# Cross attentions: the 257th key's part of the weighted sum formed for four sequences at once

**Profiler page.** One profiled execution on the slowest core, in us unless ns is written; L12 is line 12 of the kernel. 1 busy time (PEld: TensorE's weight loads), 2 busy tenths in 40 slices (PEclk: granted clock), 3 DMA queues, 4 the chain that ended last, 5 costly groups with the idle time before them and its releaser, 6 DMA issues.

```text
span 1213.4 us, 33086 instructions
## 1 busy us (share of the span) xinstructions
PE 1056.7 (87%) x13752; PEld 826.7 (68%) x13753; DVE 629.1 (52%) x1294; ACT 466.9 (38%) x1348; POOL 235.6 (19%) x513
## 2 busy tenths in 40 slices
PE   7999999987988789998799999998999968634993
PEld 5777777766767566666477777777788746524993
DVE  3677777645676623232377777764434345542441
ACT  2555555555665401111265555553223223330110
POOL 1211111130222120000132111110000020043544
PEclk9999999998997869999799999999999968766997
DMA  7111111089302211012521111114300043002222
GB/s 203 38 38 44 37 37 38 27 205 374 100 3 72 54 48 35 26 35 60 189 59 36 46 36 38 37 28 146 135 2 2 2 158 122 4 17 83 47 48 26
DMA packets 56474, 82.75 MB, mean 68 GB/s; under 512 B 9476, under 2 KB 38047, under 8 KB 56048
## 3 DMA queue, kind: packets, MB, share of 16 engines
q1 hardware_dynamic: 49760, 69.20, 18.8%
q0 software_dynamic: 6576, 11.54, 3.9%
HBM read 69.19 MB, written 13.44 MB: 68 GB/s over the span
## 4 chain that ended last, share of the span: by engine, by line
PE 77%; DVE 7%; issue 6%; POOL 3%; ACT 3%; DMA 3%; DVEq 0%; POOLq 0%; SPq 0%; ACTq 0%
PE bank L404 10%; PE bank L416 9%; PE bank L440 5%; PE bank L1824 5%; PE bank L1534 5%; PE bank L1552 4%; PE bank L476 4%; PE bank L430 3%; PE bank L2556 3%; PE bank L471 3%; PE bank L2567 2%; PE bank L1829 2%; PE bank L1882 2%; PE bank L963 1%; PE bank L371 1%
## 5 line engine op out<-in xcount | busy, mean ns | idle before, releaser
L549 ACT ACTIVATE big<-bank,softmax_max 128x257 f32<-128x257 f32 x256 | 120.2, 482 | 110.6 <-DVE softmax_max L632 110.6
L404 PE MATMUL bank<-big,xw 128*128 128x256 f32 x512 | 141.2, 400 | 0.5 <-DMA big<-in_ctxT 0.5
L416 PE MATMUL bank<-xw,big 128*128 128x256 f32 x512 | 121.4, 380 | 0.0
L638 DVE COPY big<-bank 128x512 f32<-128x512 f32 x128 | 88.4, 691 | 50.7 <-PE bank L440 50.7
L404 PEld LDWEIGHTS bank<-big,xw 128*128 128x128 f32 x512 | 89.5, 194 | 32.3 <-issue 24.0
L416 PEld LDWEIGHTS bank<-xw,big 128*128 128x128 f32 x512 | 93.0, 191 | 11.0
L325 POOL TENSOR_TENSOR big<-big,consts 128x32 f32<-128x32 f32 x64 | 18.5, 289 | 361.7 <-DVE big L653 361.7
L440 PE MATMUL bank<-consts,big 128*128 128x128 f32 x512 | 80.4, 280 | 1.4 <-DVE big L638 1.2
L653 DVE TENSOR_TENSOR big<-big,softmax_inverse 128x1028 f32<-128x1028 f32 x64 | 78.7, 1229 | 2.2
L632 DVE TENSOR_REDUCE softmax_max<-bank 128x4 f32<-128x1028 f32 x64 | 78.0, 1218 | 2.1 <-PE bank L430 2.1
L440 PEld LDWEIGHTS bank<-consts,big 128*128 128x128 f32 x512 | 58.5, 140 | 28.2 <-DVE big L638 20.8
(11 more groups left out here) (325 smaller groups left out, 1993.0 us busy)
## 6 DMA issues: line engine op xcount, KB each, us to landing
big<-in_ctxT SPq DMA_DIRECT2D x64, 257.0 KB, 2.8
big<-in_L_ffn_w SPq DMA_DIRECT2D x16, 1024.0 KB, 17.7
big<-in_L_ffn_w1T SPq DMA_DIRECT2D x8, 1024.0 KB, 12.9
big<-in_L_ffn_w2T SPq DMA_DIRECT2D x8, 1024.0 KB, 12.3
work<-row_slots SPq DMA_DIRECT2D x16, 162.5 KB, 2.4
row_slots<-zeros POOLq DMA_DIRECT2D x2, 1280.0 KB, 18.9
big<-in_L_attn_Wkv SPq DMA_DIRECT2D x1, 2048.0 KB, 11.4
scratch_in<-zeros POOLq DMA_DIRECT2D x2, 960.0 KB, 8.5
```

The costliest lines, as they stand in the source:

```text
L404: t = eng.matmul(bank_k[:, m], wk[:, k, m * P:(m + 1) * P], ctxT[b % 2][:, k, 0:2 * P], start=k == 0, stop=k == DK - 1)
L416: t = eng.matmul(bank_v[:, c], ctxT[b % 2][:, k, c * P:(c + 1) * P], wv[:, k], start=k == 0, stop=k == DK - 1)
L549: t = eng.activation(probs[b % 2][:, r], bank_s[:, r], ACT.Exp, bias=neg_max[:, b % 2, r:r + 1], accum_out=row_sum[:, b % 2, r:r + 1])
L638: eng.tensor_copy(probsT[:, c], bank_pT).then_inc(pT_ready, 1)
```

**Timings so far.**

| | us |
|---|---|
| median of 3 runs | 1211.85 (1211.34 to 1219.3) |
| the profiled execution | 1215.03, span 1213.4 |
| TensorE busy (PE) | 1056.7 (87%), weight loads 826.7 |
| VectorE busy (DVE) | 629.1 (52%) |
| ScalarE busy (ACT) | 466.9 (38%) |
| GpSimd busy (POOL) | 235.6 (19%) |
| chain of waits, share by engine | PE 77%, DVE 7%, issue 6%, POOL 3%, ACT 3%, DMA 3% |

**Computes.**

```python
# x: (32, 32, 256), ctx: (32, 257, 256); 16 heads of 16 features
def xattn(query, ctx, Wq, bq, Wk, bk, Wv, bv, Wo, bo):
    Q = heads(query @ Wq + bq)
    K, V = heads(ctx @ Wk + bk), heads(ctx @ Wv + bv)
    scores = einsum('bhqd,bhkd->bhqk', Q, K) / sqrt(16)
    attn = softmax(scores, axis=-1)
    out = einsum('bhqk,bhkd->bhqd', attn, V)      # sum over 257 keys
    return out.transpose(0, 2, 1, 3).reshape(B, NQ, 256) @ Wo + bo
x = x + xattn(layernorm(x), ctx, ...)
```

**Change tried.** The last key's part is no longer made per sequence inside `weigh`. POOL writes the last key's probabilities of four sequences side by side (zlast), one product per tile of four sequences (`fold_last`, 64 columns) brings them to 32 rows, DVE writes them masked by sequence (`last_out`, 32x256), and `last_parts` makes the tile's last-key part by eight products of 32 rows by 128 columns in the bank of the output projection. DVE adds it to the tile's features (`add_last`, 128x256) once the four sequences' sums are there, and `output` waits for that. The output projection, the statistics that follow it and their reciprocal roots move two iterations later. The table vlast is made with four products instead of eight and covers 128 partitions; the masks it needs are built on POOL once, by nine small operations.

```diff
-for _name, _n in (("ident", P), ("qmask", HPG), ("scaled_qmask", HPG), ("vmask", HPG), ("fold", SEQ), ("own_batch", SEQS * 8),
+for _name, _n in (("ident", P), ("qmask", HPG), ("scaled_qmask", HPG), ("vmask", HPG), ("fold", SEQ),
...
@@ -100,6 +100,7 @@
         rstd = sb("rstd", [P, TILES])
         minus_half = sb("minus_half", [P, TILES])
         parity = sb("parity", [P, 2])
+        last_masks = sb("last_masks", [P, 2 + 2 + 16 + 8 + 4 + 8 + 2 * SEQ])
...
         x_loaded = [sem(f"x_loaded{i}") for i in range(2)]
-        parity_ready = sem("parity_ready")
+        parity_ready = sem("parity_and_masks_ready")
+        MASKS = 2 + 9
...
-            (ctx_a, ctx_b, kt_a, kt_b, v_all, p_a, p_b, probsT, qbd_a, qbd_b, z_a, z_b, zt_a, zt_b, last_ctx, klast,
+            (ctx_a, ctx_b, kt_a, kt_b, v_all, p_a, p_b, probsT, qbd_a, qbd_b, z_a, z_b, zlastT, last_ctx, klast,
              last_rep, vlast, odd_a, odd_b, norm_a, norm_b) = carve(
                 big, [DK * CTX] * 4 + [3 * 2 * D] + [GROUPS * CTX] * 2 + [2 * GROUPS * P] + [DK * 2 * SEQ] * 2
-                + [32] * 2 + [P] * 2 + [DK * SEQS] * 2 + [DK * P, 4 * D] + [DK * SEQ] * 2 + [D] * 2)
+                + [32] * 2 + [2 * P] + [DK * SEQS] * 2 + [DK * D, 2 * D] + [DK * SEQ] * 2 + [D] * 2)
...
-            zlast = [z_a, z_b]
-            zlastT = [zt_a, zt_b]
+            zlast = [t.rearrange("p (a s r) -> p a s r", a=2, s=4) for t in (z_a, z_b)]
+            zlastT = zlastT.rearrange("p (m s q) -> p m s q", m=DK, s=4)
             last_ctx, klast = (t.rearrange("p (k s) -> p k s", k=DK) for t in (last_ctx, klast))
-            last_rep = last_rep.rearrange("p (k s i) -> p k s i", k=DK, i=GROUPS)
-            vlast = vlast.rearrange("p (s h n) -> p s h n", s=4, h=PAIRS)
+            last_rep = last_rep.rearrange("p (k n) -> p k n", k=DK)
+            vlast = vlast.rearrange("p (u n) -> p u n", u=2)
+            row_half, half_rows, pair_sums, four_sums, own_seq, own_heads, half_fold = carve(
+                last_masks, [2, 2, 16, 8, 4, 8, 2 * SEQ])
...
             pT_done = signal("xattn_pT_done", 2 * SEQS)
-            zT_done = signal("xattn_zT_done", SEQS)
+            zT_done = signal("xattn_zT_done", TILES)
             pT_ready = signal("xattn_pT_ready", 2 * SEQS)
-            zT_ready = signal("xattn_zT_ready", SEQS)
+            zT_ready = signal("xattn_zT_ready", TILES)
             pv_done = signal("xattn_pv_done", SEQS)
             odd_ready = signal("xattn_odd_ready", SEQS)
             oT_ready = signal("xattn_oT_ready", SEQS)
-            proj_done = signal("xattn_proj_done", TILES)
+            proj_done = signal("xattn_last_and_proj_done", 2 * TILES)
+            last_added = signal("xattn_last_added", TILES)
             xbias_ready = signal("xattn_xbias_ready", TILES)
             x_done = signal("xattn_x_done", TILES)
...
             def tile_after(b):
+                return (b - 7) // 4 if b >= 7 and (b - 7) % 4 == 0 else None
+
+            def fold_at(b):
+                return b // 4 - 1 if b >= 4 and b % 4 == 0 else None
+
+            def last_at(b):
                 return (b - 5) // 4 if b >= 5 and (b - 5) % 4 == 0 else None
...
-            bank_zT = bank[0:32, O_BANK, 256:384]
+            bank_zT = bank[:, O_BANK, 256:256 + DK * SEQ]
...
                 def spread_last(b):
                     eng.wait_ge(weights_ready, since(weights_ready) + b + 1)
-                    if b > 1:
-                        eng.wait_ge(zT_done, since(zT_done) + b - 1)
+                    t, own = divmod(b, 4)
+                    if own == 0 and t > 1:
+                        eng.wait_ge(zT_done, since(zT_done) + t - 1)
                     eng.tensor_tensor(
-                        zlast[b % 2].rearrange("p (i g) -> p i g", g=GROUPS),
-                        probs[b % 2][:, :, CTX - 1].unsqueeze(1).broadcast_to([P, 8, GROUPS]),
-                        const("own_batch")[:, 8 * b:8 * b + 8].unsqueeze(2).broadcast_to([P, 8, GROUPS]),
+                        zlast[t % 2][:, :, own],
+                        probs[b % 2][:, :, CTX - 1].unsqueeze(1).broadcast_to([P, 2, GROUPS]),
+                        row_half.unsqueeze(2).broadcast_to([P, 2, GROUPS]),
                         ALU.mult).then_inc(z_ready, 1)
+
+                def build_masks():
+                    made = Chain(eng, parity_ready, 2)
+                    vm, fold = const("vmask"), const("fold")
+                    for i in range(2):
+                        eng.tensor_tensor(half_rows[:, i:i + 1], vm[:, 2 * i:2 * i + 1], vm[:, 2 * i + 1:2 * i + 2],
+                                          ALU.add).then_inc(parity_ready, 1)
+                        eng.tensor_tensor(row_half[:, i:i + 1], vm[:, i:i + 1], vm[:, i + 2:i + 3],
+                                          ALU.add).then_inc(parity_ready, 1)
+                    eng.tensor_tensor(own_heads.rearrange("p (r a) -> p r a", a=2),
+                                      const("group_mask").unsqueeze(2).broadcast_to([P, GROUPS, 2]),
+                                      parity[:, 0:2].unsqueeze(1).broadcast_to([P, GROUPS, 2]),
+                                      ALU.mult).then_inc(parity_ready, 1)
+                    made.n += 5
+                    made.link(eng.tensor_tensor(pair_sums, fold[:, 0:16], fold[:, 16:32], ALU.add))
+                    by_two = pair_sums.rearrange("p (n i) -> p n i", i=2)
+                    made.link(eng.tensor_tensor(four_sums, by_two[:, :, 0], by_two[:, :, 1], ALU.add))
+                    by_two = four_sums.rearrange("p (n i) -> p n i", i=2)
+                    eng.tensor_tensor(own_seq, by_two[:, :, 0], by_two[:, :, 1], ALU.add).then_inc(parity_ready, 1)
+                    eng.tensor_tensor(half_fold.rearrange("p (m q) -> p m q", m=DK),
+                                      fold.unsqueeze(1).broadcast_to([P, DK, SEQ]),
+                                      half_rows.unsqueeze(2).broadcast_to([P, DK, SEQ]),
+                                      ALU.mult).then_inc(parity_ready, 1)
 
                 eng.wait_ge(klast_ready, since(klast_ready) + 1)
                 build_qbd(0)
+                if L == "L0x":
+                    build_masks()
                 for b in range(SEQS):
                     if b + 1 < SEQS:
                         build_qbd(b + 1)
@@ -386,13 +422,12 @@
                     t.then_inc(klast_done, 1)
 
                 def last_values():
-                    eng.wait_ge(last_spread, since(last_spread) + DK)
+                    eng.wait_ge(last_spread, since(last_spread) + 2 * DK)
                     eng.wait_ge(v_ready, since(v_ready) + 1)
-                    for s in range(4):
+                    for u in range(2):
                         for k in range(DK):
-                            t = eng.matmul(bank[0:32, V_BANK + s // 2, (s % 2) * D:(s % 2) * D + D],
-                                           last_rep[:, k, 8 * s:8 * s + 8].rearrange("p s i -> p (s i)"), wv[:, k],
-                                           start=k == 0, stop=k == DK - 1)
+                            t = eng.matmul(bank[:, V_BANK, u * D:(u + 1) * D], last_rep[:, k, u * P:(u + 1) * P],
+                                           wv[:, k], start=k == 0, stop=k == DK - 1)
                     t.then_inc(vlast_done, 1)
...
-                def transpose_last(b):
-                    eng.wait_ge(z_ready, since(z_ready) + b + 1)
-                    if b > 0:
-                        eng.wait_ge(oT_ready, since(oT_ready) + b)
-                    eng.transpose(bank_zT, zlast[b % 2], ident).then_inc(zT_done, 1)
+                def fold_last(c):
+                    if c == 0:
+                        eng.wait_ge(parity_ready, MASKS)
+                    eng.wait_ge(z_ready, since(z_ready) + 4 * c + 4)
+                    oT_read(4 * c + 4)
+                    rows = slice((c % 4) * 32, (c % 4 + 1) * 32)
+                    eng.matmul(bank_zT[rows], zlast[c % 2].rearrange("p a s r -> p (a s r)"), half_fold,
+                               start=True, stop=True).then_inc(zT_done, 1)
+
+                def last_parts(c):
+                    eng.wait_ge(zT_ready, since(zT_ready) + c + 1)
+                    oT_read(min(4 * c + 5, SEQS))
+                    rows = slice((c % 4) * 32, (c % 4 + 1) * 32)
+                    for m in range(DK):
+                        for r in range(GROUPS):
+                            at = m * P + r * 32
+                            t = eng.matmul(bank_out[r * 32:(r + 1) * 32, m], vlast[rows, c // 4, at:at + 32],
+                                           zlastT[rows, m].rearrange("p s q -> p (s q)"), start=True, stop=True)
+                    t.then_inc(proj_done, 1)
 
                 def output(c):
-                    eng.wait_ge(oT_ready, since(oT_ready) + 4 * c + 4)
+                    eng.wait_ge(last_added, since(last_added) + c + 1)
+                    if c < TILES - 1:
+                        oT_read(4 * c + 7)
```

(89 more changed lines are left out.)

**After the run.** The kernel now needs 2.9% less time.

The changed kernel took 1176.74 us, the median of four runs (1174.85 to 1182.73), beside 1211.59 us for the kernel before: a ratio of 0.9705, with a 95% interval from 0.9674 to 0.9735. That is 35 us less.

The account below looks back on a forecast made before the run. TensorE was taken to bound both cross attentions. 39 us removed, 14 added and 1 gained on balance make 26 us less, 1 us held back for handshakes: 1211.85 becomes about 1187 us, 8 times in 10 between 1178 and 1199 us.

Parts of the forecast that it names:

- What bounds the kernel: Both cross attentions: TensorE, busy for all of 204.00 and 208.00 us, sets the time; DVE, at 71%, doesn't become the limit.
- the price of what was removed: Per sequence, two groups of eight last-key instructions at 0.25 us and the small transpose at 0.11 us: 0.61 us, 39 us in all.
- The products of 128 columns: Sixteen last-key instructions added per tile of four sequences: 0.75 us, taken between 0.4 and 1.0 us.
- The fold: One added product per tile of four sequences, put at 0.1 us.
- Once per cross attention: Table vlast with half the products may give back 2 us at the start; the ends lose 1 us.
- The add ahead of the last projection: End of each cross attention: one more DVE add before the last projection, about 0.6 us each.
- The new handshakes: Further waits between TensorE and DVE in each tile; 1 us of the gain was held back for them.
- The strongest case against: TensorE idle 2 us per tile for DVE's add and moved projection: 32 us lost, about 1219 us; slower by over 1%: 0.04.
- the forecast's own 1 us for the two ends: Loss forecast for one more DVE add at the end of each cross attention, about 0.6 us each, taken as 1 us.

**Why the direction was right and the size too small.**

**What bounds the kernel: right.** The forecast was that TensorE bounds both cross attentions and that DVE would not take its place. In the changed kernel TensorE is busy for all of 184 and 192 us of them at the full clock, DVE for 76 to 77%. So what was taken out of TensorE's order came out of the time.

**The main cause.** The medians differ by 35 us, the two profiled executions by 39.5 us. Of the latter, 31.8 us lie between the first and the last scores of the two cross attentions, which last 206.3 and 206.4 us instead of 222.0 and 222.5 us; 1.8 us of them are only moved, since one output projection of each attention now stands behind the last scores. In the cross attentions the last key's part cost 0.74 us in each of 64 sequences, 47 us in all; its new form costs 1.2 us in each of 16 tiles, 19 us; and the first iterations are 3.5 us shorter, because the table of the last keys' values takes half the products. More than half of the 0.74 us is not arithmetic. The order before made the weighted sum of a sequence in four blocks, by turns over 32 rows and over 128 rows, and each block has a fixed cost of about 0.14 us beside its products; the order after makes it in one. Three blocks fewer are 0.42 us, the products themselves 0.2 us and the small transpose 0.11 us, together 0.73 us. With all products kept and only their order changed, so that the two 32-row blocks became one and the two 128-row blocks another, the kernel before fell from 1210.9 to 1196.1 us, each iteration by 0.27 us. That is worth 15 us by itself, and needs no new array, mask or add.

The Trainium skill, "TensorEngine Tiling (Array Packing)", section "Key Properties", says that a change of tiling mode drains TensorE. This trace agrees: a block of eight 32x32 instructions took 0.25 us and one of sixteen 0.35 us, so each block carries about 0.15 us that its number of products doesn't explain.

**The step that failed first: the price of what was removed.** The forecast took 0.61 us per sequence from the steps between starts of the last-key groups and the small transpose, 39 us in all. It charged to those groups only the time up to the next group's start. But they also divided the products over the other keys into two blocks, and those took 0.72 us in two blocks and 0.59 us in one. Without the last key's part the kernel before had iterations of 5.87 us instead of 6.61 us where they hold nothing else, so 0.74 us per sequence and 47 us in all: 8 us more than forecast. Its time fell from 1210.9 to 1160.0 us, with an interval from 43 to 56 us less.

**The products of 128 columns: right.** They were put at 0.75 us per tile, between 0.4 us if only the number of instructions counted and 1.0 us if only the columns did, and cost 0.77 us: the iteration that holds them lasts 6.64 us with them and 5.87 us without. Of this 0.57 us is the block itself; the rest stands at its two edges.

**The fold: wrong by a factor of four.** It was put at 0.1 us, the price of the small transpose in the same place. It costs 0.43 us, 5 us more over 16 tiles. The weight load of the transpose followed the transposes before it with no gap; that of the fold waited 0.17 us, and so the values' products behind it began with an exposed load. With the fold as a product of 128 by 128, the shape of its neighbours, the iteration fell from 6.51 to 6.31 us, so about half of its cost is the change of shape. The kernel's time doesn't show these 3 us: 1173.55 us beside 1176.61, with intervals that overlap.

**Once per cross attention: right in kind, low by 1.5 us on the table.** For the table 2 us were forecast at the start of the first attention only; the two first iterations got 1.94 and 1.53 us shorter. The add ahead of the last projection was put at 0.6 us each. At the end of the second attention it shows: TensorE waited 1.61 us for it ahead of the last projection, where it had waited 1.09 us for DVE's last write of the sum, 0.5 us more. At the end of the first attention the next stage's work stands there, and nothing can be seen: from the last scores of the first attention to the first scores of the second it took 354.8 us before and 355.5 and 354.2 us in two profiles of the changed kernel.

**The new handshakes: no price in the iterations.** The strongest case against was that TensorE would wait for DVE's add in each tile, 2 us each time. TensorE had no idle time in the bulk of either attention, from the third iteration to the last scores. Only where the work of the next stage comes in, at the end of the first attention, does it wait once for DVE's addition of the projection, 0.68 us; at that place it had waited 0.86 us for DVE's small copy before. Just behind it a wait of 0.60 us for the division of the last probabilities is new.

**What is left.** With the measured terms and the forecast's own 1 us for the two ends, 47 less 19, plus 3.5 us and less 1 us, the forecast would have been about 1181 us, inside its range. So the mis-sized terms explain about 6 of the 10 us by which it was off. No term accounts for the other 4 us, and the measured difference, 32 to 39.5 us by its interval, doesn't hold the 30.5 us of this sum. Code that the change doesn't touch differs between the profiles. In the first profile of each kernel, a stage near the end with the same instructions lasted 55.7 us in place of 63.2 us, with TensorE's granted clock at 0.80 and 0.77 on average. In other kernels with this stage unchanged it lasted 56.5 to 60.0 us, and in a second profile of the changed kernel 56.7 us. The mean clock alone doesn't order these lengths: without the last key's part the changed kernel had 59.2 us at 0.82, the second profile of the whole changed kernel 56.7 us at 0.80. Whether the change moves this stage to where it runs faster, or whether it was one long execution of the kernel before, stays open; with one profile of the kernel before the runs can't settle it.

**What to carry to other kernels.**

Count the blocks of small products of one shape, not only the products: where TensorE is the limit, joining blocks of the same rows and columns needs no further instruction, and two blocks fewer were worth 0.27 us per sequence here. To price a group for removal, compare whole iterations with and without it, or add what its neighbours gain when they meet; the step from its start to the next group's start leaves that out. A small product set between two of full shape is not a small cost (0.43 us for two instructions), and padding it to its neighbours' shape took 0.2 us off its iteration.

**What the runs showed of the hardware.**

Products into four different groups of 32 output rows run side by side: in the trace of the kernel before, the first four instructions of such a block start within 0.02 us (160.665 to 160.685 us) and the next four 0.08 us behind them, and the steps agree with a full overlap. A lone instruction of 128 columns, the small transpose, steps on by 0.11 us, so sixteen in a row would be 1.8 us by this estimate; the block of sixteen took 0.57 us, about four times 0.11 and the fixed 0.14 us. The eight instructions of 64 columns took 0.25 us, twice half of 0.11 and the same 0.14 us. So in such a block a quarter of the columns counts, and the block's fixed cost is as large as five more instructions of 128 columns in it.

The shape that the trace prints doesn't say whether a change has a price: the transpose of 32 columns and the fold are both shown as 128*32 between groups of 128*128, and only the fold's weight load waited. The Trainium skill, "TensorEngine Tiling (Array Packing)", section "Restrictions", says that column tiling excludes the transpose mode for float32. The trace fits with that, as the transpose, which then can't be one of column tiling, had no gap on either side, but no run here tried a transpose in another mode.
